# Gathering P V in two blocks of four key chunks per half instead of four blocks of two, with the copy of the result moved up, in a cross-attention and FFN kernel

## The chip, the cores and the metric

The kernel runs on one core of a Trainium2 chip. The metric is the device time of one execution in microseconds (us): 3211.74 us, the median of three runs (3211.21 to 3216.44). The trace comes from one profiled execution of its own, which took 3214.12 us with a span of 3212.3 us from its first to its last instruction.

## What is computed

The reference is one cross-attention layer and one gated feed-forward layer, both with residuals, on x of 8 x 1024 x 512 and a context of the same shape, with 16 heads of 32 channels, all in fp32. What matters here is the attention:

```python
q = _split_heads(q_in @ Wq.T)
k = _split_heads(mem @ Wk.T)
v = _split_heads(mem @ Wv.T)
scores = jnp.einsum('bhqd,bhkd->bhqk', q, k) / jnp.sqrt(jnp.float32(D_HEAD))
scores = jnp.where(mem_mask, scores, -jnp.inf)
attn = jax.nn.softmax(scores, axis=-1)
out = jnp.einsum('bhqk,bhkd->bhqd', attn, v)
...
return out @ Wo.T
```

Here q_in is the layernorm of x and mem the context. The feed-forward layer behind it is not touched by the change.

## The kernel before

Three stages run one after the other: `project` makes q, k and v, `attend` makes the unnormalised attention output and the inverse of the softmax sums, and `finish` divides, projects with Wo and runs the feed-forward layer. The change is in `attend` alone.

`attend` takes the work in 64 halves. A half n is one group of four heads of one batch element (32 groups) with 512 of its 1024 queries. A half has 32 units u, numbered key chunk by key chunk: unit u is head u % 4 with key chunk u // 4 of 128 keys. Every engine has its order written out by hand, and counting semaphores tie the engines together.

**TensorE** walks the units. For each it computes one score tile (128 keys x 512 queries, `unit`, L558) into one of three PSUM banks (`RING`), and then as a rule one `fill`: a score tile in the other orientation (128 queries x 512 keys, L597), from which the row maxima for a later half are taken, in one of four PSUM banks (`MRING`). A half has 33 fills: 32 such tiles and one `turn` (L601), a transpose of the finished negative maxima, which falls on u = 23; u = 31 has two fills. A fill must wait until the fill four places earlier has been read (`m_free`, L589 and L590), and a unit until the unit three places earlier has been read (`read_out`, L556 and L557). At certain units, behind the unit and its fill, a `gather` block is put in: the products of V with the probabilities of some key chunks, four heads side by side in 32-column pieces of the array (L570), summed over the chunks in the one bank `out_bank`. Each of its products shows as two records, so two chunks are 16 records. Behind the gather at u = 19, `make_sums` (L582, 24 records) adds up the softmax denominators of the half before; it uses a score bank.

**VectorE** reduces each fill's tile to row maxima (`take`, L682), combines them once per half (`combine`, L694), splits the turned maxima into two parts behind the turn (L687 and L689), and takes the reciprocal of one half's sums behind the fill of u = 6 (`invert`, L701).

**ScalarE** takes the exponential of each score tile into `prob` (L668). At u = 20 it first copies the sums out (`take_sums`, L656). `take_raw` (L650) copies the unnormalised result of the half before out of `out_bank`; it stands behind the exponential of unit `RAW_AT` and waits until the last gather block of that half is done. The first gather block of a half waits for that copy (L566). Ahead of the exponentials of a key chunk ScalarE waits until the gather of the half before has read that chunk's `prob` (L664).

**GpSimd** adds up six of the eight probability chunks for the denominators (L639), 20 additions a half. **SyncE** issues all DMAs in order. In a half it stores the raw result of the half before, then stores an inverse, then, once the maxima are split, writes them into `q_stack` for the next half (`set_maxima`, L483), and then moves the sums. Unit 0 of the next half waits for these maxima (L555).

With the numbers before (`BLOCKS` 4, `PER` 8, `CHUNKS` 2, `GATHER_AT` 4) a gather block stands behind the units 3 (the last block of the half before), 11, 19 and 27, and the raw copy behind the exponential of unit 5.

Of the kernel before, what the change touches and what calls it, by code (L numbers as in the profile page):

```python
# [364 lines left out]
def attend(nc, q_half, k_half, v_rows, mask_rows, inverse_rows, ident, attended, weights, nat, loaded):  # L365
# [7 lines left out]
    with ExitStack() as ctx:  # L373
# [11 lines left out]
        MRING = 4  # L385
        LAG = 5
        AHEAD = 14
        BLOCKS = 4
        PER = U // BLOCKS
        CHUNKS = KC // BLOCKS  # L390
        GATHER_AT = 4
        BEFORE_SUMS = U - 16 + GATHER_AT
        ADDED = 6
        A = HG * (ADDED - 1)
        RAW_AT = GATHER_AT + 1
        INVERT = 6
        W = BLK // DH

# [38 lines left out]
        def place(n, u):  # L437

            return n * U + max(n - 1, 0) + u + (n > 0 and u >= BEFORE_SUMS)
# [21 lines left out]
        def _(sp):  # L461
            def load_q(g, j):
                p = g % 2
                for row, s in enumerate((0, 0, 1)):
                    sp.dma_start(q_stack[p][row * DH:(row + 1) * DH, j, :, :].bitcast(F32),
                                 q_half[s][g, :, j * BLK:(j + 1) * BLK].rearrange("(h d) t -> d h t", h=HG)
                                 ).then_inc(q_loaded[p][j], 16)
# [9 lines left out]
            def load_v(g):  # L477
                sp.dma_start(v_in[g % 2][:], v_rows[g]).then_inc(v_loaded[g % 2], 16)
# [23 lines left out]
            def half(n):  # L502
                g = n // 2
                if n > 0:
# [3 lines left out]
                    if n % 2 == 0 and g + 1 < NG:  # L508
                        for h in range(HG):
                            load_k(g + 1, h)  # L510
                        load_q(g + 1, 1)
                        sp.wait_ge(gathered, n * BLOCKS)
                        load_v(g + 1)
# [37 lines left out]
        def _(pe):  # L551
# [9 lines left out]
            def gather(n, step):  # L561
                p = n // 2 % 2
                if step == 0:
                    pe.wait_ge(v_loaded[p], n // 4 * 16 + 16)
                    if n > 0:
                        pe.wait_ge(raw_made, n)  # L566
                pe.wait_ge(read_out, place(n, (step + 1) * PER - 1) + 1)
                for kc in range(CHUNKS * step, CHUNKS * (step + 1)):
                    for h in range(HG):
                        last = nc.tensor.matmul(out_bank[h * DH:(h + 1) * DH, :], v_in[p][:, kc, h * DH:(h + 1) * DH],  # L570
                                                prob[kc][:, h, :], tile_position=(0, h * DH),
                                                start=kc == 0, stop=kc == KC - 1)
                last.then_inc(gathered, 1)

            def make_sums(n):
                bank = score[sums_place(n) % RING]
                pe.wait_ge(pool_added, (n + 1) * A)
                pe.wait_ge(read_out, sums_place(n) - (RING - 1))
                parts = [acc[n % 2]] + prob[ADDED:]
                for k, part in enumerate(parts):  # L580
                    for h in range(HG):
                        last = nc.tensor.matmul(bank[h * DH:(h + 1) * DH, :], ones_block[:], part[:, h, :],  # L582
                                                start=k == 0, stop=k == len(parts) - 1, tile_position=(0, h * DH))
                last.then_inc(scored, 1)
# [23 lines left out]
            for n in range(NH):  # L608
                for u in range(U):
# [3 lines left out]
                    if u % PER == GATHER_AT - 1:  # L613
                        if u >= PER:
                            gather(n, u // PER - 1)
                        elif n > 0:
                            gather(n - 1, BLOCKS - 1)
                    if u == BEFORE_SUMS - 1 and n > 0:
                        make_sums(n - 1)
            gather(NH - 1, BLOCKS - 1)  # L620
            make_sums(NH - 1)
# [21 lines left out]
        def _(act):  # L643
            act.wait_ge(ones_set, 128)

            def take_raw(n):
                act.wait_ge(gathered, n * BLOCKS + BLOCKS)
                if n > 1:
                    act.wait_ge(stored[n % 2], n // 2 * 16)
                nc.scalar.activation(raw[n % 2][:], out_bank[:], ACT.Copy).then_inc(raw_made, 1)  # L650
# [7 lines left out]
            for n in range(NH):  # L658
                for u in range(U):
# [8 lines left out]
                    nc.scalar.activation(prob[kc][:, h, :], score[place(n, u) % RING][:], ACT.Exp).then_inc(read_out, 1)  # L668
                    if u == RAW_AT and n > 0:
                        take_raw(n - 1)  # L670
# [399 lines left out]
def block_program(nc, x, context, mask, wq, wk, wv, wo, wr, wkf, wvf, mu_r, mu_k, out):  # L1070
# [6 lines left out]
    with ExitStack() as ctx:  # L1077
        ident = ctx.enter_context(nc.sbuf_tensor("ident", [P, P], F32))
        identity_made = ctx.enter_context(nc.semaphore("identity_made"))
        with ExitStack() as scope:  # L1080
            w = [[scope.enter_context(nc.sbuf_tensor(f"qkv_w{k}_{s}", [P, C, D], F32R)) for s in range(2)] for k in range(3)]
            with ExitStack() as space:
                nat, loaded = weight_space(nc, space, "qkv", 3)
                prepare_weights(nc, "qkv", [wq, wk, wv], nat, loaded, w, ident, identity_made, 0, mask, mask_rows.ap())
            project(nc, x, context, w[0], w[1], w[2], ident,
                    [t.ap().rearrange("b g p t -> b p g t") for t in q_half],
                    [t.ap().rearrange("b g p t -> b p g t") for t in k_half], v_rows.ap())

        with ExitStack() as scope:
            later = [wo, wr, wkf, wvf]  # L1090
            early = len(later) // 2
            nat, loaded = weight_space(nc, scope, "o", early)
            attend(nc, [t.ap().rearrange("b g p t -> (b g) p t") for t in q_half],
                   [t.ap().rearrange("b g p t -> (b g) p t") for t in k_half],
                   v_rows.ap().rearrange("b g p c d -> (b g) p c d"), mask_rows.ap(), inverse_rows.ap(), ident,
                   attended.ap(), later[:early], nat, loaded)
            w = [[scope.enter_context(nc.sbuf_tensor(f"ork_w{k}_{s}", [P, C, D], F32R)) for s in range(2)]
                 for k in range(len(later))]
            with ExitStack() as space:
                nat1, loaded1 = weight_space(nc, space, "k", len(later) - early)  # L1100
                prepare_weights(nc, "ork", later, nat + nat1, loaded + loaded1, w, ident, identity_made, early)
            finish(nc, x, attended.ap().rearrange("(b g) p t -> b g p t", g=G),
                   inverse_rows.ap().rearrange("(b g j) h t -> b j h g t", g=G, j=NB), (mu_r, mu_k), w[0], w[1], w[2], w[3],
                   ident, nat, out)
# [23 lines left out]
```

## Time and profile before

| | |
|---|---|
| median of three runs | 3211.74 us |
| the profiled execution | 3214.12 us |
| its span | 3212.3 us |
| `project`, up to about 633 us of the span | TensorE busy 592 us |
| `attend`, 633 to 2389 us | 1756 us, TensorE busy 1721 us |
| `finish`, from 2389 us | TensorE busy 765 us |

Times are in microseconds from the start of the span. PE is TensorE's matmuls, PEld its weight loads, DVE VectorE, ACT ScalarE, POOL GpSimd, SP SyncE. "Busy" TensorE does not mean TensorE at its peak, since the matmuls are pipelined and their ends modelled; what a stretch costs is read from the distance between the starts of its instructions. In a timeline an "xN" joins N equal instructions that follow each other. PEclk is the TensorE clock that the chip granted, as a share of its upper level. In brackets stands how long the engine was idle before, and what ended that.

### The profile page before, as it was taken

To read this page: it belongs to the slowest core of one execution; us is meant where nothing else is said; L and a number is where in the kernel's file an instruction comes from. 1 tells how busy PE (TensorE), PEld (TensorE's weight loads), DVE (VectorE), ACT (ScalarE), POOL (GpSimd) and SP (SyncE) were. 2 spreads that over 40 slices of the span, in tenths; PEclk is the share of its full clock that TensorE was granted. 3 is DMA by queue.
4 is the path that set the end of the run, shared out by engine and by line. 5 is a ranking of instruction groups with operands and counts; after the bars stand their busy time and mean duration, and the time that the engine had idled before them with its cause. 6 is when DMAs were issued, how large, how long until landed. Compare 5 with 4: busy or idle time off the path is not lost. (4 is left out here: it accounts for less than half of the span.)

```text
span 3212.3 us, 46801 instructions
## 1 busy us (share of the span) xinstructions
PE 3078.1 (96%) x16048; PEld 1997.4 (62%) x16048; DVE 2161.1 (67%) x3793; ACT 1553.3 (48%) x2891; POOL 1781.6 (55%) x1355
## 2 busy tenths in 40 slices
PE   6999999789999999999999999999975999999998
PEld 5888888545555555555555555555534888888887
DVE  4544445277777777777777777777724777777875
ACT  2222222146666666666666666666652433433342
POOL 0000000059999999999999999999962222222120
PEclk8999999879999999999999999999986999999999
DMA  5655555443232323232323232323113233233221
GB/s 183 212 207 195 199 199 180 156 108 94 68 94 68 94 68 94 68 94 69 94 71 94 69 97 70 94 69 92 48 38 91 66 104 104 64 93 104 91 65 52
DMA packets 209967, 331.14 MB, mean 103 GB/s; under 512 B 40065, under 2 KB 74953, under 8 KB 209801
## 3 DMA queue, kind: packets, MB, share of 16 engines
q1 hardware_dynamic: 209800, 329.06, 34.0%
q8 instruction: 88, 1.44, 0.2%
q14 instruction: 79, 0.64, 0.1%
HBM read 209.20 MB, written 118.10 MB: 102 GB/s over the span
## 5 line engine op out<-in xcount | busy, mean ns | idle before, releaser
L682 DVE TENSOR_REDUCE b_part_max<-b_m 128x1 f32<-128x512 f32 x2048 | 1260.3, 679 | 437.1 <-PE b_m L597 437.0
L639 POOL TENSOR_TENSOR b_acc<-b_acc,b_prob 128x512 f32<-128x512 f32 x1024 | 1275.5, 1283 | 0.0
L668 ACT ACTIVATE b_prob<-b_score 128x512 f32<-128x512 f32 x2048 | 1047.3, 622 | 427.7 <-PE b_score L558 422.8
L558 PE MATMUL b_score<-b_q_stack,b_k_stack 99*128 99x512 f32 x2048 | 854.8, 423 | 21.8 <-DMA b_q_stack<-b_max_half 12.7
L597 PE MATMUL b_m<-b_k_stack,b_q_stack 97*128 97x512 f32 x2048 | 818.2, 408 | 23.4 <-DMA b_k_stack<-mask_rows 23.0
L558 PEld LDWEIGHTS b_score<-b_q_stack,b_k_stack 99*128 99x128 f32 x2048 | 386.2, 189 | 407.5 <-issue 212.7
L570 PE MATMUL b_out<-b_prob,b_v_in 128*32 128x512 f32 x4096 | 494.9, 601 | 1.0 <-ACT b_prob L668 1.0
L597 PEld LDWEIGHTS b_m<-b_k_stack,b_q_stack 97*128 97x128 f32 x2048 | 394.0, 192 | 116.4 <-DVE b_part_max L682 45.1
L639 POOL TENSOR_TENSOR b_acc<-b_prob 128x512 f32<-128x512 f32 x256 | 320.7, 1287 | 162.7 <-ACT b_prob L668 162.7
L271 POOL TENSOR_TENSOR a_rstd<-a_variance,a_power 128x4 f32<-128x4 f32 x16 | 16.2, 1011 | 519.4 <-DVE a_variance L321 519.4
L570 PEld LDWEIGHTS b_out<-b_prob,b_v_in 128*32 128x32 f32 x4096 | 107.2, 109 | 241.0 <-issue 177.6
L847 POOL TENSOR_TENSOR c_a_half<-c_a_in,c_a_half 128x2048 fp32r<-128x2048 f32 x16 | 78.0, 4875 | 254.3 <-ACT c_a_half L908 254.3
L36 PE MATMUL c_v<-ork_w,c_a_half 128*128 128x512 f32 x768 | 180.3, 394 | 25.6 <-POOL c_a_half L847 25.6
L36 PE MATMUL c_a<-c_xk,ork_w 128*128 128x512 f32 x768 | 185.7, 401 | 9.5 <-DVE c_xk L1008 7.6
L36 PE MATMUL c_v<-ork_w,c_kact 128*128 128x512 f32 x768 | 183.2, 397 | 0.0
L36 PE MATMUL a_p<-a_xT,qkv_w 128*128 128x512 f32 x768 | 183.0, 394 | 0.0
L36 PE MATMUL a_p<-qkv_w,a_cT 128*128 128x512 f32 x768 | 182.7, 394 | 0.0
L36 PEld LDWEIGHTS c_v<-ork_w,c_a_half 128*128 128x128 f32 x768 | 146.2, 190 | 57.2 <-POOL c_a_half L847 25.8
L36 PE MATMUL c_a<-ork_w,c_xr 128*128 128x512 f32 x768 | 181.7, 395 | 0.0
L36 PE MATMUL a_p<-a_cT,qkv_w 128*128 128x512 f32 x768 | 176.7, 389 | 0.0
L36 PEld LDWEIGHTS c_a<-c_xk,ork_w 128*128 128x128 f32 x768 | 146.4, 191 | 46.3 <-issue 8.0
L849 POOL TENSOR_TENSOR c_rstd<-c_variance,c_power 128x4 f32<-128x4 f32 x16 | 16.1, 1008 | 275.2 <-DVE c_variance L983 275.2
(85 smaller groups left out, 2804.6 us busy)
## 6 DMA issues: line engine op xcount, KB each, us to landing
b_q_stack<-q_half SPq DMA_DIRECT2D x192, 256.0 KB, 4.5
b_k_stack<-k_half SPq DMA_DIRECT2D x384, 128.0 KB
q_half<-a_q_out SPq DMA_DIRECT2D x32, 1024.0 KB, 5.9
k_half<-a_k_out SPq DMA_DIRECT2D x32, 1024.0 KB, 5.4
a_x_in<-in_x_dram SPq DMA_DIRECT2D x16, 1024.0 KB, 7.5
a_c_in<-in_ctx_dram SPq DMA_DIRECT2D x16, 1024.0 KB, 5.4
v_rows<-a_v_out SPq DMA_DIRECT2D x64, 256.0 KB, 2.9
b_v_in<-v_rows SPq DMA_DIRECT2D x32, 512.0 KB, 6.7
```

The source lines that it names most:

```text
L36: last = nc.tensor.matmul(out, stat(s, c), mov(m, c), start=n == 0, stop=n == 3 * C - 1)
L271: nc.gpsimd.tensor_tensor(rstd[:], variance[:], power[:], ALU.pow).then_inc(rstd_made, 1)
L558: nc.tensor.matmul(score[place(n, u) % RING][:], k_stack[p][:, h, kc * P:(kc + 1) * P], q_stack[p][:, n % 2, h, :], start=True, stop=True) ...
L570: last = nc.tensor.matmul(out_bank[h * DH:(h + 1) * DH, :], v_in[p][:, kc, h * DH:(h + 1) * DH], prob[kc][:, h, :], tile_position=(0, h * DH),
L597: last = nc.tensor.matmul(bank[:], q_stack[p][0:STACK, t % 2, h, qt * P:(qt + 1) * P], k_stack[p][0:STACK, h, j * BLK:(j + 1) * BLK], star ...
L639: nc.gpsimd.tensor_tensor(total[:, h, :], prob[0][:, h, :] if kc == 1 else total[:, h, :], prob[kc][:, h, :], ALU.add).then_inc(pool_added, 1)
L668: nc.scalar.activation(prob[kc][:, h, :], score[place(n, u) % RING][:], ACT.Exp).then_inc(read_out, 1)
L682: nc.vector.tensor_reduce(part_max[t % 2][:, col, j:j + 1], bank[:], mybir.AxisListType.X, ALU.max).then_inc(m_free, 1)
L847: nc.gpsimd.tensor_tensor(a_half[1][:], a_in[:], a_half[0][:].bitcast(F32), ALU.subtract).then_inc(a_low, 1)
L849: nc.gpsimd.tensor_tensor(rstd[:], variance[:], power[:], ALU.pow).then_inc(rstd_made, 1)
```

## The change

Two constants of `attend` change. With `BLOCKS = 2`, `PER` becomes 16 and `CHUNKS` 4: a half has two gather blocks of four key chunks each (32 records instead of 16), behind unit 19 for the first four chunks of the half and behind unit 3 of the next half for the last four. The blocks behind units 11 and 27 are gone. All counts of `gathered` follow `BLOCKS` (L512, L647 and L664). With `RAW_AT = 3`, ScalarE's copy of the result stands behind the exponential of unit 3 rather than that of unit 5.

```diff
         MRING = 4
         LAG = 5
         AHEAD = 14
-        BLOCKS = 4
+        BLOCKS = 2
         PER = U // BLOCKS
         CHUNKS = KC // BLOCKS
         GATHER_AT = 4
         BEFORE_SUMS = U - 16 + GATHER_AT
         ADDED = 6
         A = HG * (ADDED - 1)
-        RAW_AT = GATHER_AT + 1
+        RAW_AT = GATHER_AT - 1
```

## Rows read from the trace of the kernel before

**Rows 1.** Busy time by stage: length, busy us of PE, PEld, DVE, ACT, POOL, PEclk, DMA, GB/s

```profile
700.00:2300.00 1600.00, 1592.83 (x9207) 823.65 (x9206) 1214.19 (x2167) 1034.38 (x2046) 1496.40 (x1202) 1.00 0.31 81
```

**Rows 2.** Who waited for whom, 700 to 2300 us: total us, times, longest

```profile
PEld b_m L597 <- DVE b_part_max L682: 31.3, 125, 0.3
```

**Rows 3.** Timeline of TensorE through one half: start us, length us, instruction

```profile
1502.24 0.50 PE L558 MATMUL b_score<-b_q_stack,b_k_stack 99*128 99x512 f32 x1
...
1504.23 0.40 PE L558 MATMUL b_score<-b_q_stack,b_k_stack 99*128 99x512 f32 x1
...
1504.98 0.50 PE L558 MATMUL b_score<-b_q_stack,b_k_stack 99*128 99x512 f32 x1
...
1506.30 0.39 PE L597 MATMUL b_m<-b_k_stack,b_q_stack 97*128 97x512 f32 x1
1506.62 1.92 PE L570 MATMUL b_out<-b_prob,b_v_in 128*32 128x512 f32 x16
1508.47 0.50 PE L558 MATMUL b_score<-b_q_stack,b_k_stack 99*128 99x512 f32 x1
1508.81 0.40 PE L597 MATMUL b_m<-b_k_stack,b_q_stack 97*128 97x512 f32 x1
1509.05 0.40 PE L558 MATMUL b_score<-b_q_stack,b_k_stack 99*128 99x512 f32 x1
...
1509.52 0.40 PE L558 MATMUL b_score<-b_q_stack,b_k_stack 99*128 99x512 f32 x1
...
1512.45 1.92 PE L570 MATMUL b_out<-b_prob,b_v_in 128*32 128x512 f32 x16
...
1516.88 0.50 PE L558 MATMUL b_score<-b_q_stack,b_k_stack 99*128 99x512 f32 x1
...
1518.63 0.27 PE L601 MATMUL b_m<-ident,b_neg_max 128*16 128x128 f32 x1
...
1526.55 0.50 PE L597 MATMUL b_m<-b_k_stack,b_q_stack 97*128 97x512 f32 x1
1526.98 1.92 PE L570 MATMUL b_out<-b_prob,b_v_in 128*32 128x512 f32 x16
1528.83 0.50 PE L558 MATMUL b_score<-b_q_stack,b_k_stack 99*128 99x512 f32 x1
```

**Rows 4.** Timeline of VectorE through the same half

```profile
1504.98 3.01 DVE L682 TENSOR_REDUCE b_part_max<-b_m 128x1 f32<-128x512 f32 x5
...
1519.97 2.46 DVE L682 TENSOR_REDUCE b_part_max<-b_m 128x1 f32<-128x512 f32 x4
1523.41 5.47 DVE L682 TENSOR_REDUCE b_part_max<-b_m 128x1 f32<-128x512 f32 x9 [0.98 <-PE b_m L597]
```

**Rows 5.** Timeline of ScalarE through the same half

```profile
1502.87 1.09 ACT L668 ACTIVATE b_prob<-b_score 128x512 f32<-128x512 f32 x2 [2.02 <-PE b_score L558]
1503.84 0.60 ACT L650 ACTIVATE b_raw<-b_out 128x512 f32<-128x512 f32 x1
1504.32 3.07 ACT L668 ACTIVATE b_prob<-b_score 128x512 f32<-128x512 f32 x6
...
1517.51 4.02 ACT L668 ACTIVATE b_prob<-b_score 128x512 f32<-128x512 f32 x8
```

**Rows 6.** Timeline of VectorE before the first half: reductions with a full queue of fills

```profile
641.79 19.82 DVE L682 TENSOR_REDUCE b_part_max<-b_m 128x1 f32<-128x512 f32 x33 [23.12 <-PE b_m L597]
```

**Rows 7.** Timeline of TensorE in the first half, which has 42 fills

```profile
686.17 0.50 PE L597 MATMUL b_m<-b_k_stack,b_q_stack 97*128 97x512 f32 x1
...
686.77 0.50 PE L597 MATMUL b_m<-b_k_stack,b_q_stack 97*128 97x512 f32 x1
```

**Rows 8.** Timeline of GpSimd through the same half

```profile
1503.61 5.01 POOL L639 TENSOR_TENSOR b_acc<-b_prob 128x512 f32<-128x512 f32 x4 [1.69 <-ACT b_prob L668]
```

**Rows 9.** Timeline of TensorE at the end of half 62: turn, then next half's first unit

```profile
2348.67 0.27 PE L601 MATMUL b_m<-ident,b_neg_max 128*16 128x128 f32 x1 [0.80 <-DVE b_neg_max L694]
2352.27 1.22 PE L558 MATMUL b_score<-b_q_stack,b_k_stack 99*128 99x512 f32 x2 [3.33 <-DMA b_q_stack<-b_max_half]
```

## The prediction

> **What bounds the kernel now.** I read the table of busy time by stage first, for the long even stretch of `attend` [rows 1]: TensorE is busy 1592.83 of 1600 us and its granted clock is 1.00, while VectorE has 1214, ScalarE 1034 and GpSimd 1496. TensorE runs one ordered list of instructions, so the time of a half is the sum of the distances between their starts. That is what the timeline of TensorE is read for [rows 3]. From unit 4 of one half (1502.24) to unit 4 of the next (1528.83) lie 26.59 us. The halves are alike: the 1600 us of [rows 1] are 60.2 times this, and their 2046 ScalarE instructions, 34 a half, are 60.2 halves too. The pieces are: units 4 to 11 and their block up to 1508.47 (6.23), units 12 to 19, block and sums up to 1516.88 (8.41), units 20 to 31 and 0 to 3 with two blocks up to 1528.83 (11.95).
>
> In a run of units TensorE takes 0.47 us per unit and fill (1509.05 to 1509.52). A block of four waves (16 records, four side by side) takes 1.85 from its start to the next unit (1506.62 to 1508.47); block and sums together, ten waves, take 4.43 (1512.45 to 1516.88). So a wave is (4.43 - 1.85) / 6 = 0.43 us, and four of them leave an overhead at each block.
>
> Then I looked at who reads what TensorE writes. VectorE with a full queue takes 33 reductions in 19.82 us, first start to last end [rows 6]. With the last one's 0.68 taken off, that is (19.82 - 0.68) / 32 = 0.598 us each. **So in a run of units VectorE is slower (0.598) than TensorE (0.47), and only the blocks, in which TensorE sends it nothing, let it catch up.** Four banks of fills cover the difference for some eight pairs. Now TensorE waits for VectorE only 31.3 us in 1600 [rows 2], nearly all in the run up to unit 3, which has nine fills and a full queue at its end: its fifth reduction ends at 1523.41 + 5.47 - 4 x 0.598 = 1526.49 [rows 4], and the ninth fill, which needs that bank, starts at 1526.55 [rows 3], 0.06 later. Where the queue stays full, one unit and one fill cost VectorE's 0.60: 686.17 to 686.77 in the first half [rows 7].
>
> **What the change takes away.** Two blocks a half go, but not their waves. One block stretches the list from fill 1506.30 to unit 1508.47, 2.17; without it that would be 0.24 (1508.81 to 1509.05), and four waves are 1.72. The first fill behind a block starts 0.34 after its unit (1508.47 to 1508.81), 0.10 more than the plain 0.24. So a block's own overhead is 2.17 - 1.72 - 0.24 + 0.10 = 0.31, two of them 0.62 a half.
>
> The raw copy takes 0.48 of ScalarE's time (1503.84 to 1504.32 [rows 5]) in the run behind unit 4. It holds up unit 9: 1504.23 to 1504.98 is 0.75 instead of 0.47, and 0.10 more for the fill behind it, together 0.38 a half. Moved behind the exponential of unit 3, the copy waits for the block and runs while unit 4 is being computed. The trace doesn't show this place; the nearest row is the sums copy behind their ten waves: the first exponential behind it starts 1517.51 - 1516.88 = 0.63 after its unit [rows 3, 5], the same 0.63 as without any copy in front (1502.24 to 1502.87). I take a cost of nothing; the other end is the 0.48 that it takes now, and then the longer waits below cover most of it. ScalarE's wait ahead of `prob` being overwritten asks for a block of the half before that ended over ten units earlier, both before and after. SyncE stores the raw result about 0.5 earlier and loads V behind a block that ends 1.72 later, 16 units ahead of its next use; nothing of that is on the path.
>
> By these alone a half would be 1.00 shorter.
>
> **What it adds.** Runs of 8 units become runs of 16, and VectorE can't follow. I work each run out from its first unit as time 0, where VectorE is idle, and the rows give its first reductions as they are.
>
> Run of units 4 to 19, 16 fills. The fourth to eighth reductions are one row, with the reciprocal ahead of them: it starts at 1504.98 and ends at 1507.99, which is 5.75 behind 1502.24 [rows 3, 4]. The twelfth ends 4 x 0.598 later, at 8.14. The sixteenth fill needs that bank and starts at 8.20 (plus 0.06). TensorE alone would have it at 0.34 + 15 x 0.47 = 7.4, so about 0.8 is lost. A block behind a fill that waited starts 0.43 later (1526.55 to 1526.98 [rows 3]): 8.63. Then eight waves and the six of the sums: 4.43 + 4 x 0.43 = 6.15. Unit 20 starts at 14.78; before it was 6.23 + 8.41 = 14.64. **+0.14.**
>
> Run of units 20 to 31 and 0 to 3, 17 fills, one of them the turn. Behind the splitting of the maxima, reductions of fills 5 to 8 end at 1519.97 + 2.46 = 1522.43, 5.55 behind 1516.88 [rows 3, 4]. That of fill 13 ends 5 x 0.598 later, at 8.54; fill 17 starts at 8.60, its block at 9.03, and with 1.85 + 1.72 unit 4 starts at 12.60, before 11.95. **+0.65.**
>
> A half becomes 14.78 + 12.60 = 27.38 us, 0.79 more. In both blocks VectorE needs 4 x 0.6 = 2.4 us for what it has left and the block lasts over 3.5, so it is idle again at the next run, as assumed.
>
> 61 halves (1 to 61) are even: 61 x 0.79 = 48. Half 0 is paced by VectorE already; halves 62 and 63 have few fills or none, two blocks fewer, and longer runs paced by ScalarE: I take +1 for all three, between -2 and +4. The profiled execution (3214.12) becomes 3263; the median of the runs is 2.4 below it, so **3261 us**. The unsure term is the gap from a reduction's end to the fill, 0.06 or a little more or less (0.1 either way per run, 12 us in all): 3246 to 3277 for this case.
>
> **The rivals.** *First, the gain without the bill*: the queue of fills holds up (VectorE makes up time that I don't see), and the half falls by 1.00: 61 us less, 3151. For it: VectorE has 400 us of idle time in the stretch [rows 1], and TensorE waits for it hardly at all now. Against it: the idle time is in the blocks, and 0.598 is constant over 33 reductions [rows 6]. GpSimd would still fit, as it idles 1.69 a half [rows 8]. The Trainium skill, "TensorEngine Tiling (Array Packing)", section Tiling Modes, Key Properties, says that changing the tiling mode drains TensorE; by that, fewer changes can only give time back, the 0.31 per block above, which the trace agrees with, and by that rule alone the result is faster.
>
> *Second, half the bill*: the waits come out at about 1.0 a half rather than 1.8 and cancel the gain; 3205 to 3218. The single stall in the rows fits the full price, which speaks against it.
>
> *Third, the maxima come late*, slower still. After the change one block fewer lies between the turn and unit 0. Fill 13 would start at 5.55 + 0.598 + 0.06 = 6.21 and unit 0 0.34 later, at 6.55 behind unit 20. From the turn to a unit that waited for the maxima is 3.60 (2348.67 to 2352.27 [rows 9]); the turn is at 1.75 [rows 3], and VectorE here first finishes a reduction, which I estimate at 0.5: 5.85. The margin is 0.7. Once the maxima land over 1.1 late (beyond 6.95), each microsecond is lost in full, as up to then VectorE catches up meanwhile: landing 1.0 beyond that gives 61 more, 3322; landing a little beyond, 3270 to 3300.
>
> *Fourth, the change doesn't do what it says*: the copy isn't right behind the block because ScalarE still has exponentials to finish. At the pace of 0.48 it is done with unit 3 long before a block of 3.6 ends, so I give this nothing.
>
> **How the numbers follow.** The main case 0.78, the first rival 0.09, the second 0.04, the third 0.09. 0.2% (6 us) is about what a measurement of this kernel tells from no change. The range takes the main case (3246 to 3277), a little below, and the nearer part of the third rival: 3240 to 3290. Faster by over 0.2%: 0.10; within: 0.04; slower: 0.86.
>
> **What would show it.** Right: a half of about 27.4; TensorE's waits for VectorE at the fills rising from 0.5 us a half to nearly 2, spaced 0.6 from the tenth or eleventh fill of each run on; both blocks at some 3.57 to the next unit (with sums 6.15); no 0.75 between units 8 and 9; the raw copy ahead of unit 4's exponential, 0.63 behind the unit. Wrong: fills 0.47 apart to the end of a run (first rival), or unit 0 waiting for a DMA (third). What would sink the number is a pace of VectorE under 0.55 or waves that are not 0.43 in a longer block.

## The result and the profile after

The changed kernel takes 3263.29 us (median of five runs, 3261.75 to 3265.23) against 3214.30 us before (five runs, 3211.21 to 3217.06): a ratio of 1.0153, with a 95% interval of 1.0139 to 1.0167. It is 49 us slower. The profiled execution of the changed kernel has a span of 3261.5 us, 49.2 more than before.

The timeline of TensorE in the changed kernel, through the same half as [rows 3] (unit 4 is at 1500.38, unit 20 at 1515.16):

```profile
1500.38 0.50 PE L558 MATMUL b_score<-b_q_stack,b_k_stack 99*128 99x512 f32 x1
...
1502.37 0.40 PE L558 MATMUL b_score<-b_q_stack,b_k_stack 99*128 99x512 f32 x1
...
1502.84 0.39 PE L558 MATMUL b_score<-b_q_stack,b_k_stack 99*128 99x512 f32 x1
...
1504.47 0.42 PE L597 MATMUL b_m<-b_k_stack,b_q_stack 97*128 97x512 f32 x1
...
1504.99 0.50 PE L597 MATMUL b_m<-b_k_stack,b_q_stack 97*128 97x512 f32 x1
...
1505.59 0.50 PE L597 MATMUL b_m<-b_k_stack,b_q_stack 97*128 97x512 f32 x1
...
1508.58 0.50 PE L597 MATMUL b_m<-b_k_stack,b_q_stack 97*128 97x512 f32 x1
1509.01 3.64 PE L570 MATMUL b_out<-b_prob,b_v_in 128*32 128x512 f32 x32
1512.47 1.04 PE L582 MATMUL b_score<-b_acc,b_ones_block 128*32 128x512 f32 x8
1513.33 1.90 PE L582 MATMUL b_score<-b_prob,b_ones_block 128*32 128x512 f32 x16
1515.16 0.50 PE L558 MATMUL b_score<-b_q_stack,b_k_stack 99*128 99x512 f32 x1
...
1520.77 1.09 PE L597 MATMUL b_m<-b_k_stack,b_q_stack 97*128 97x512 f32 x2
1521.70 0.40 PE L558 MATMUL b_score<-b_q_stack,b_k_stack 99*128 99x512 f32 x1
...
1523.76 0.49 PE L597 MATMUL b_m<-b_k_stack,b_q_stack 97*128 97x512 f32 x1
1524.18 3.64 PE L570 MATMUL b_out<-b_prob,b_v_in 128*32 128x512 f32 x32
1527.75 0.50 PE L558 MATMUL b_score<-b_q_stack,b_k_stack 99*128 99x512 f32 x1
```

From unit 4 to unit 20 are 14.78 us (before 14.64), from there to the next unit 4 12.59 (before 11.95). A half is 27.37 us, and its two runs of units carry the two differences, +0.14 and +0.64. The ninth and tenth fill of the first run (1504.47, 1504.99) are where TensorE falls into step: from the tenth on the fills come every 0.60 us. The last fill of the run starts 8.20 behind unit 4, that of the other run 8.60 behind unit 20. The wait between units 8 and 9 is gone (1502.37 to 1502.84).

The timeline of VectorE in the changed kernel, the same half:

```profile
1501.16 1.89 DVE L682 TENSOR_REDUCE b_part_max<-b_m 128x1 f32<-128x512 f32 x3 [2.44 <-PE b_m L597]
1502.96 0.24 DVE L701 RECIPROCAL b_inverse<-b_sums_in 128x16 f32<-128x16 f32 x1
1503.13 7.20 DVE L682 TENSOR_REDUCE b_part_max<-b_m 128x1 f32<-128x512 f32 x12
...
1515.93 1.89 DVE L682 TENSOR_REDUCE b_part_max<-b_m 128x1 f32<-128x512 f32 x3 [4.92 <-PE b_m L597]
...
1518.25 7.84 DVE L682 TENSOR_REDUCE b_part_max<-b_m 128x1 f32<-128x512 f32 x13
```

Thirteen reductions in a row take 7.84 us, (7.84 - 0.67) / 12 = 0.598 each, as in [rows 6]. Ahead of each run VectorE was idle, now for 2.44 and 4.92 us where before it was 0.7 to 3.5 at four places. Per half it works no more than before: it is idle for longer, most of it in the blocks, and TensorE waits for it at the ends of the runs.

Who waited for whom in the changed kernel, 700 to 2300 us (total us, times, longest):

```profile
DVE b_part_max L682 <- PE b_m L597: 429.1, 117, 4.9
PEld b_m L597 <- DVE b_part_max L682: 223.0, 756, 0.4
PEld b_score L558 <- DMA b_q_stack<-b_max_half: 1.3, 4, 0.5
```

756 waits at fills, where there were 125 [rows 2], are 13 in each of the 58.5 halves of this stretch. VectorE's own waits for fills are 429.1 us at 117 places, two a half and 7.3 us a half; before, they were 6.4 us a half (383.8 in 60.2 halves):

```profile
DVE b_part_max L682 <- PE b_m L597: 383.8, 240, 3.5
```

The last line of the changed kernel says that unit 0 did wait for its maxima in four halves. The latest of these, with the unit 20 before it:

```profile
1132.03 0.50 PE L558 MATMUL b_score<-b_q_stack,b_k_stack 99*128 99x512 f32 x1
...
1138.92 0.50 PE L558 MATMUL b_score<-b_q_stack,b_k_stack 99*128 99x512 f32 x1 [0.20 <-DMA b_q_stack<-b_max_half]
```

Unit 0 starts 6.89 behind unit 20 there, not 6.54, and the half still lasts 27.37 us from unit 4 to unit 4: this wait cost nothing.

The timeline of ScalarE in the changed kernel:

```profile
1500.52 0.60 ACT L650 ACTIVATE b_raw<-b_out 128x512 f32<-128x512 f32 x1 [3.38 <-PE b_out L570]
1501.02 8.33 ACT L668 ACTIVATE b_prob<-b_score 128x512 f32<-128x512 f32 x16
```

The copy starts 0.14 behind the start of unit 4, and the first exponential 0.64 behind it, as without a copy (0.63 [rows 3, 5]).

### The profile page after: what moved, and what is told of

It is laid out like the page before. It is cut to its first block and busy times, and to the rows that moved or that the text cites. A ratio compares the mean times of both kernels' runs of the same rounds, so it can differ in the third digit from the quotient of the medians.

```text
span 3261.5 us, 46801 instructions
## 1 busy us (share of the span) xinstructions
PE 3129.6 (96%) x16048; PEld 1982.5 (61%) x16048; DVE 2149.2 (66%) x3793; ACT 1574.5 (48%) x2891; POOL 1781.1 (55%) x1355
## 5 line engine op out<-in xcount | busy, mean ns | idle before, releaser
L668 ACT ACTIVATE b_prob<-b_score 128x512 f32<-128x512 f32 x2048 | 1060.3, 637 | 111.1 <-PE b_score L558 107.4
L597 PE MATMUL b_m<-b_k_stack,b_q_stack 97*128 97x512 f32 x2048 | 908.1, 447 | 29.6 <-DMA b_k_stack<-mask_rows 22.7
L558 PE MATMUL b_score<-b_q_stack,b_k_stack 99*128 99x512 f32 x2048 | 838.4, 415 | 13.6 <-DMA b_q_stack<-b_max_half 13.2
L570 PE MATMUL b_out<-b_prob,b_v_in 128*32 128x512 f32 x4096 | 470.8, 600 | 0.9 <-ACT b_prob L668 0.9
L570 PEld LDWEIGHTS b_out<-b_prob,b_v_in 128*32 128x32 f32 x4096 | 120.7, 110 | 266.4 <-issue 249.7
L656 ACT ACTIVATE b_sums<-b_score 128x512 f32<-128x512 f32 x64 | 38.3, 599 | 376.6 <-PE b_score L582 376.6
L36 PE MATMUL c_v<-ork_w,c_a_half 128*128 128x512 f32 x768 | 180.0, 394 | 25.4 <-POOL c_a_half L847 25.4
```

Source lines behind the costliest of these rows:

```text
L36: last = nc.tensor.matmul(out, stat(s, c), mov(m, c), start=n == 0, stop=n == 3 * C - 1)
L558: nc.tensor.matmul(score[place(n, u) % RING][:], k_stack[p][:, h, kc * P:(kc + 1) * P], q_stack[p][:, n % 2, h, :], start=True, stop=True) ...
L597: last = nc.tensor.matmul(bank[:], q_stack[p][0:STACK, t % 2, h, qt * P:(qt + 1) * P], k_stack[p][0:STACK, h, j * BLK:(j + 1) * BLK], star ...
L656: nc.scalar.activation(sums[:], score[sums_place(n) % RING][:], ACT.Copy).then_inc(read_out, 1)
```

## The experiments

The theory: TensorE is held at the end of each long run by four banks of fills that VectorE empties at 0.598 us each. The rivals: the long blocks or the moved copy cost something by themselves; VectorE limits by its share of the time; the maxima come late.

**The copy alone.** Four blocks as before.

```diff
-        RAW_AT = GATHER_AT + 1
+        RAW_AT = GATHER_AT - 1
```

> Four blocks of two chunks as before, only the raw copy moved up behind unit 3. Theory (runs of 8 units stay inside the queue of four fills): the wait at unit 9 goes, 0.38 us a half, a half of 26.2 us, 3214 - 61 x 0.38 = 3191 us. Rival (the moved copy is what costs, by holding ScalarE's exponentials behind the block): slower than before, about 3214 + 61 x 0.5 = 3244 us.

Measured: 3186.43 us, ratio 0.991 (0.9894 to 0.9927), 28 us faster than before. TensorE's timeline of this kernel, from unit 4 (1515.24) over its block to unit 12 (1521.04):

```profile
1515.24 0.50 PE L558 MATMUL b_score<-b_q_stack,b_k_stack 99*128 99x512 f32 x1
...
1517.23 0.40 PE L558 MATMUL b_score<-b_q_stack,b_k_stack 99*128 99x512 f32 x1
...
1517.70 0.39 PE L558 MATMUL b_score<-b_q_stack,b_k_stack 99*128 99x512 f32 x1
...
1519.19 1.92 PE L570 MATMUL b_out<-b_prob,b_v_in 128*32 128x512 f32 x16
1521.04 0.50 PE L558 MATMUL b_score<-b_q_stack,b_k_stack 99*128 99x512 f32 x1
```

5.80 us instead of 6.23: the 0.75 between units 8 and 9 has become 0.47. The edit gives 28 / 61 = 0.46 a half, of which this run shows 0.43, a little more than the 0.38 of the sum. This half of the change is a gain, and the kernel with it alone beats both the kernel before and the changed one.

**The blocks alone.** Two blocks, the copy behind unit 5.

```diff
-        BLOCKS = 4
+        BLOCKS = 2
```

> Two blocks of four chunks, the raw copy left behind unit 5. Theory: the run of units 4 to 19 ends when VectorE allows its sixteenth fill, so a wait of 0.38 us at unit 9 is covered by it; the half stays at 27.37 us and the time at that of both edits, 3263 us (3260 to 3267). Rival (the two edits act each for itself, and the blocks cost 49 + 23 us): 3263 + 23 = 3286 us.

Measured: 3263.27 us, ratio 1.0153 (1.0136 to 1.0170), the same as with both edits. TensorE's timeline of this kernel:

```profile
1500.62 0.50 PE L558 MATMUL b_score<-b_q_stack,b_k_stack 99*128 99x512 f32 x1
...
1502.60 0.40 PE L558 MATMUL b_score<-b_q_stack,b_k_stack 99*128 99x512 f32 x1
...
1503.36 0.50 PE L558 MATMUL b_score<-b_q_stack,b_k_stack 99*128 99x512 f32 x1
...
1509.24 3.64 PE L570 MATMUL b_out<-b_prob,b_v_in 128*32 128x512 f32 x32
```

Its waits at fills, 700 to 2300 us:

```profile
PEld b_m L597 <- DVE b_part_max L682: 147.7, 521, 0.4
```

The wait of 0.76 between units 8 and 9 is there (1502.60 to 1503.36), and still the block starts 8.62 behind unit 4, where it starts 8.63 behind with the copy moved. What ScalarE loses early in the run, TensorE would have waited for VectorE later anyway: the waits at fills are 521 here and 756 with both edits. The two edits don't add: the copy is worth 28 us with short runs and nothing with long ones.

**Fast reductions, both edits.** VectorE reduces half of the columns: the kernel leaves half of the keys out of the row maxima.

```diff
-                    nc.vector.tensor_reduce(part_max[t % 2][:, col, j:j + 1], bank[:], mybir.AxisListType.X, ALU.max
+                    nc.vector.tensor_reduce(part_max[t % 2][:, col, j:j + 1], bank[:, 0:BLK // 2], mybir.AxisListType.X, ALU.max
```

> Both edits, and VectorE reduces only the first 256 of each fill's 512 columns, so half of the keys are left out of the row maxima. Theory (VectorE's pace with four banks is the whole loss): VectorE now takes under 0.47 us a fill, no fill waits, the run of units 4 to 19 and its blocks last 7.44 + 0.33 + 6.15 = 13.9 us, the other run 7.60 + 0.33 + 3.57 = 11.5 us, a half 25.4 us: 3263 - 61 x 1.95 = 3144 us, within 10. Rival (long blocks themselves cost, or the maxima come late): the time stays near 3263 us, above 3230.

Measured: 3147.70 us, ratio 0.979 (0.9774 to 0.9807), 116 us below the changed kernel. TensorE's timeline of this kernel, the blocks from one unit 3 to the next:

```profile
1490.59 3.64 PE L570 MATMUL b_out<-b_prob,b_v_in 128*32 128x512 f32 x32
1501.97 3.64 PE L570 MATMUL b_out<-b_prob,b_v_in 128*32 128x512 f32 x32
...
1516.07 3.64 PE L570 MATMUL b_out<-b_prob,b_v_in 128*32 128x512 f32 x32
```

1516.07 - 1490.59 = 25.48 us a half, expected 25.4. The blocks are as long as in the changed kernel, so it isn't they that cost.

**Fast reductions, four blocks.** The same edit in the kernel before.

> Four blocks and the raw copy behind unit 5 as before, and VectorE reduces only 256 of 512 columns (half of the keys are left out of the row maxima). Theory: in runs of 8 units only the fills before the block at unit 3 waited, some 0.2 us a half: 26.4 us a half, 3214 - 61 x 0.2 = 3202 us; so with fast reductions two blocks beat four by about 1.0 us a half, 60 us. Rival (VectorE limits the kernel before as well, through its share of the time): some 50 us faster or more, 3165 us or less.

Measured: 3200.55 us, ratio 0.9957 (0.9940 to 0.9973), 14 us faster. TensorE's timeline of this kernel, the blocks behind unit 19 of two halves:

```profile
1504.60 1.92 PE L570 MATMUL b_out<-b_prob,b_v_in 128*32 128x512 f32 x16
...
1531.02 1.92 PE L570 MATMUL b_out<-b_prob,b_v_in 128*32 128x512 f32 x16
```

A half is 26.42 us, 0.17 less than before, so VectorE's share of the time limits the kernel before hardly at all. Both edits together make the kernel 53 us faster (3147.70 against 3200.55; 26.42 - 25.48 = 0.94 a half) where the reductions keep up, and 49 us slower where they don't. How much of the 0.94 is the blocks' and how much the copy's was not measured with fast reductions.

**Eight blocks of one chunk**, the copy behind unit 3.

```diff
-        BLOCKS = 2
+        BLOCKS = 8
```

> Eight blocks of one chunk a half and the raw copy behind unit 3: the same waves in runs of 4 units. Theory: against four blocks with the same copy (3186 us) four more blocks at 0.31 us each, 1.24 us a half, less the 0.2 us that fills still wait there: 3186 + 61 x 1.04 = 3249 us (3240 to 3262). Rival (a block costs nothing beyond its waves): 3186 - 12 = 3174 us.

Measured: 3245.37 us, ratio 1.0102 (1.0085 to 1.0118). Against the kernel with four blocks and the moved copy that is 59 us, 59 / 61 / 4 = 0.24 a block net of the fills' waits that go with it; 0.31 less the 0.2 / 4 expected is 0.26. Read directly in this kernel's trace (not shown), from the last fill ahead of a block (1511.25) to the unit behind it (1512.57) are 1.32 us: less two waves of 0.43, less the plain 0.24, plus the 0.10 of the first fill behind the block, that is 0.32. A block has a price of its own, and the number of blocks has a best value between: with the copy moved, 3245, 3186 and 3263 us for eight, four and two.

**Three banks for fills**, four for scores, both edits.

```diff
-        RING = 3
-        MRING = 4
+        RING = 4
+        MRING = 3
```

> Both edits, with three PSUM banks for the fills and four for the scores instead of four and three. Theory: the last fill of each run waits for one more reduction, 0.598 us twice a half: a half of 28.57 us, 3263 + 61 x 1.2 = 3336 us. Rival (the waits come from VectorE's share of the time, not from the length of the queue): 3263 us, or less with the fourth score bank.

Measured: 3336.08 us, ratio 1.0384 (1.0367 to 1.0401), 73 us above the changed kernel: 1.2 us a half, twice one reduction. TensorE's timeline of this kernel, units 4, 20 and 4:

```profile
1508.23 0.50 PE L558 MATMUL b_score<-b_q_stack,b_k_stack 99*128 99x512 f32 x1
...
1523.59 0.50 PE L558 MATMUL b_score<-b_q_stack,b_k_stack 99*128 99x512 f32 x1
...
1536.78 0.50 PE L558 MATMUL b_score<-b_q_stack,b_k_stack 99*128 99x512 f32 x1
```

The two parts of a half are 15.36 and 13.19 us, where the changed kernel has 14.78 and 12.59: some 0.6 more in each run, as expected. The work of every engine is the same; only the queues' lengths have changed, with one bank less for the fills and one more for the scores.

**The turn three fills later**, both edits.

```diff
-        AHEAD = 14
+        AHEAD = 11
```

> Both edits, with the turn three fills later (AHEAD 11: unit 26 instead of 23). Theory: the turn moves by some 1.5 us and the maxima land at 7.3 to 7.4 us behind unit 20, against 6.95 from which on it costs: unit 0 waits for the maxima and the half grows by 0.4 us, 3263 + 24 = 3287 us. If the margin is larger than 0.7 us: 3263 us, unchanged.

Measured: 3327.91 us, ratio 1.0363 (1.0346 to 1.0381), 65 us above the changed kernel and not the 24 expected. TensorE's timeline of this kernel in two halves, with unit 20 of the second at 1521.07 (not shown), then the busy time of three stretches (length, busy us with counts of PE, PEld, DVE, ACT and POOL, granted clock, DMA share, GB/s):

```profile
1497.47 0.58 PE L558 MATMUL b_score<-b_q_stack,b_k_stack 99*128 99x512 f32 x1 [0.77 <-DMA b_q_stack<-b_max_half]
1497.85 0.63 PE L597 MATMUL b_m<-b_k_stack,b_q_stack 97*128 97x512 f32 x1
...
1499.13 0.63 PE L558 MATMUL b_score<-b_q_stack,b_k_stack 99*128 99x512 f32 x1
...
1524.21 0.27 PE L601 MATMUL b_m<-ident,b_neg_max 128*16 128x128 f32 x1
...
1528.62 0.50 PE L558 MATMUL b_score<-b_q_stack,b_k_stack 99*128 99x512 f32 x1 [0.75 <-DMA b_q_stack<-b_max_half]
1528.96 0.40 PE L597 MATMUL b_m<-b_k_stack,b_q_stack 97*128 97x512 f32 x1
```

```profile
1497.40:1500.00 2.60, 2.53 (x7) 1.97 (x8) 2.44 (x4) 1.40 (x3) 2.60 (x3) 0.57 0.05 6
1500.00:1504.00 4.00, 4.00 (x19) 1.11 (x21) 1.44 (x3) 0.98 (x2) 1.36 (x2) 0.50 0.85 195
1528.00:1535.00 7.00, 6.38 (x43) 3.01 (x44) 4.09 (x7) 2.66 (x6) 4.55 (x4) 1.00 0.43 116
```

Two things add up. Unit 0 waits for the maxima in every half of the stretch, and starts 1528.62 - 1521.07 = 7.55 behind unit 20. That is 0.60 beyond the 6.95 from which it should cost, and most halves are 27.97 us, 0.60 longer than the changed kernel's: 61 x 0.60 = 37 us. The rule held; the landing was set 0.2 too early. The other 24 us of the profiled execution (3324.23 us, 61 above the changed kernel) are TensorE's clock: in eleven halves the wait at unit 0 is followed by a stretch at half of it (granted clock 0.57 and 0.50, units and fills 0.43 apart instead of 0.24), and most of those halves last 29.5 or 31.1 us. The median of the runs is 4 us above this execution; what those 4 are was not traced.

## Why the prediction was right, point by point

- **A half of 27.38 us**: 27.37 measured. The two runs were worked out as 14.78 and 12.60; they are 14.78 and 12.59. The last fills were set at 8.20 and 8.60 and are at 8.20 and 8.60, so the gap of 0.06 between a reduction and the fill that it frees, read at a single place of the trace before, held at the ends of the runs: 0.05 or 0.06 at 116 of the 117 in the stretch.
- **A block's own overhead, 0.31**: by the run with eight blocks 0.24 net of the fills' waits, or 0.32 read directly. Waves of 0.43 held in longer blocks: eight waves take 3.46 to the sums (1509.01 to 1512.47), four took 1.74 (1512.45 to 1514.19 before), so the four added are 1.72.
- **The copy at no cost**: shown by the 0.64 above, and by the copy alone. Its gain of 0.38 a half was a little small (0.46), which changed nothing, as the long run swallows it.
- **The three uneven halves, +1**: of the 49.2 us of span, 46.9 are the 61 halves between unit 4 of half 1 and unit 4 of half 62 (1668.63 us, before 1621.77). One step missed here: half 0 was taken to be paced by VectorE already, and so to be no longer, but from its first unit to unit 4 of half 1 it takes 34.42 us instead of 32.45, 2.0 more. The 48 of the sum was 1.3 too much and the +1 was 1.3 too little, and that these cancel is luck. The 2.4 us taken off for the median were not there either: over five runs the kernel before has a median of 3214.30, about that of its profiled execution (3214.12), so the forecast of 3261 lies 2 below the 3263.29.
- **First rival** (the gain without the bill) fell: VectorE's pace stayed at 0.598. Its size was nearly right under another condition: with fast reductions in both, the two edits take 0.94 off a half (26.42 to 25.48), where the sum had 1.00. The drain at a change of tiling mode that the Trainium skill names in "TensorEngine Tiling (Array Packing)", section Tiling Modes, Key Properties, agrees with the overhead per block, though no run shows that the overhead is this drain. Here it was worth less than what the longer runs cost.
- **Third rival** (late maxima) cost nothing, but came closer than the margin of 0.7 says: in most halves unit 0 isn't behind a DMA and starts as at 1521.70, 6.54 behind unit 20 (expected 6.55), but in four halves it waited for one. With the later turn the maxima land at 7.55; the turn itself moved by 1524.21 - 1521.07 - 1.75 = 1.39, so here they land at some 6.2 in most halves, by this estimate, and at 6.89 in the latest, just short of the 6.95 from which they cost. Beyond that they would have cost more than the rival said, since with the later turn the clock comes on top.
- **One sign was mis-sized**: the waits of TensorE for VectorE were to rise to nearly 2 us a half. The row says 223.0 / 58.5 = 3.8. What is lost on the path is near 2: 13 waits of 0.598 - 0.47 = 0.13, and 0.1 ahead of each block, 1.9, which is also what fast reductions give back (27.37 - 25.48 = 1.89). The row counts the weight loader's idle time, 0.30 at each wait, so more than half of it delays nothing.

## What to carry to other kernels

Where a producer is faster than its consumer between pauses, the pauses are what lets the consumer catch up: gathering small interruptions into few large ones saves their overhead, but lengthens the stretch that the queue between the two must bridge. Work out, for the longest run, when the place for item i comes free (when the consumer ends the item that lies one queue's length earlier) against when the producer would want it; it takes the consumer's pace, the producer's pace, the queue's length and one observed release. And take apart changes that come together: here one edit gains 28 us alone and nothing beside the other, so the pair looked like one loss.

## What was not expected

With the later turn, a wait at unit 0 that in most halves is under a microsecond (0.77 us in the row) was followed, in eleven halves, by a fall of TensorE's granted clock from 2.4 to 1.2 GHz. The fall cost about 1.5 or 3.2 us in that half, where the wait itself cost 0.6. In the changed kernel, where unit 0 waits in four halves only and for 0.5 us at most, TensorE waits for VectorE 13 times a half and its clock isn't lowered by that: it is granted in full throughout the stretch, as in [rows 1]. Busy time of the changed kernel, columns as in [rows 1]:

```profile
700.00:2300.00 1600.00, 1593.85 (x8940) 787.46 (x8941) 1168.92 (x2106) 1026.19 (x1991) 1451.00 (x1167) 1.00 0.30 79
```

Why the clock fell in some of these halves and not in others, with nearly the same wait ahead of each (0.75 to 0.77 us in nine of the eleven, 1.1 and 1.3 in two), was not tried and stays open.
